# Whole 32-bit operands instead of split ones, in a cross-attention and soft mixture-of-experts kernel

## The diff under test

- The host lays out the inputs: the context comes transposed and padded, weights with the partition first, an expert's three pieces side by side (one DMA of 12 KB per partition), biases and gains as columns, rows already broadcast.
- Only the second element's keys and all values are still made from split operands. Every other product takes whole 32-bit operands, one `matmul` for three.
- Gate and up: the weights are stationary (128 x 128), the slots move (128 columns), so the hidden values come out transposed, the biases are added per partition by ScalarE and VectorE, and the hidden transposes and bias products are gone. Down is one 32-bit product per 128 rows.
- Attention's values are multiplied head by head into half of the array's columns.
- The weight ring has five places; no expert weight is touched by ScalarE, VectorE or GpSimd.
- The turns, and which of ScalarE and VectorE moves which result, are new lists; the products that keep the clock up are gone, ten warm-up transposes are left.

```diff
-RING = 3
+RING = 5
-        def project_hidden(e, w):
-            ...
-            pe.matmul(dst, pick[:, e:e + 1].to_broadcast([P, R]), bias_rows[:, w, :], start=True, stop=False)
-            product(dst, [
-                tuple(expert_slots(half, c, e) for half in (sl_hi, sl_lo))
-                + tuple(half[:, at, c * F:c * F + F] for half in (w_hi, w_lo)) for c in range(DC)], first=False
-            ).then_inc((s_gate_t, s_up_t)[w], 1)
+        def project_hidden(e, w):
+            ...
+            for f in range(FC):
+                for c in range(DC):
+                    first = w * PIECE + c * F + f * P
+                    mm = pe.matmul(dst[:, f * R:f * R + R], wraw[:, e % RING, first:first + P], expert_slots(c, e),
+                                   start=c == 0, stop=c == DC - 1)
+            mm.then_inc((s_gate_t, s_up_t)[w], 1)
-        def transpose_hidden(e):
-            ...
-            product(bank(DOWN_BANK)[:, 0:D], [
-                (hT_hi[:, e % 2, f, :], hT_lo[:, e % 2, f, :], w_hi[:, at, f * D:f * D + D], w_lo[:, at, f * D:f * D + D])
-                for f in range(FC)]).then_inc(s_dn_t, 1)
+            for f in range(FC):
+                first = 2 * PIECE + f * D
+                mm = pe.matmul(bank(DOWN_BANKS[e % 2])[:, 0:D], hid[:, e % 2, f, :], wraw[:, e % RING, first:first + D],
+                               start=f == 0, stop=f == FC - 1)
+            mm.then_inc(s_dn_t, 1)
+        def first_keys(c, i):
+            if i == 0:
+                pe.wait_ge(s_ctx_in[c], 16)
+                pe.wait_ge(s_k_in[c], 16)
+            dst = take_turn("k", 0, i) if c == 0 else turn_bank("k", 0, i)
+            mm = pe.matmul(dst[:, 0:MP], w_s[WK][:, c, i * P:i * P + P], cT[0][:, c, :], start=c == 0, stop=c == DC - 1)
+            ...
-            for i, (qh, kh) in enumerate(((qT_hi, kT_hi), (qT_hi, kT_lo), (qT_lo, kT_hi))):
-                for j in range(2):
-                    ...
+            for j in range(2):
+                head = slice(j * DH, j * DH + DH)
+                mm = pe.matmul(bank(first + j, N)[:, 0:MP], qT[head, pair, toks], kT[b][head, pair, :],
+                               start=True, stop=True)
+            for k in range(2):
+                for t in range(MT):
+                    for j in range(2):
+                        head = 4 * half + 2 * k + j
+                        mm = pe.matmul(dst[j * DH:j * DH + DH, k * N:k * N + N],
+                                       v[b][:, t, head * DH:head * DH + DH], probs_at(b, half)[:, t, 2 * k + j, :],
+                                       start=t == 0, stop=t == MT - 1)
+            for f in range(FC):
+                done = act.activation(gate[:, e % 2, f, :], bank(GATE_UP_BANKS[GATE])[:, f * R:f * R + R], ACT.Gelu,
+                                      bias=bias_of(e, GATE, f))
+            for f in range(FC):
+                done = dve.scalar_tensor_tensor(out=hid[:, e % 2, f, :], in0=bank(GATE_UP_BANKS[UP])[:, f * R:f * R + R],
+                                                scalar=bias_of(e, UP, f), in1=gate[:, e % 2, f, :],
+                                                op0=ALU.add, op1=ALU.mult)
-            expert_lo(e, DOWN)
```

More of the change, by code:

```diff
@@ L41 @@
 PIECE = 1024
-RING = 3
-PLACES = (0, 1, 2)
+RING = 5
+DOWN_RING = 3
 GATE, UP, DOWN = range(3)
-WQ, WK, WV, WO = range(4)
+WK, WV = range(2)
+WRAP = EP - 1
+COLS = 2 * DC + 1 + E * 2 * FC
+SBUF_START = 16512
+PLACE = 3 * PIECE * 4
 def need(eng, sem, value):
@@ L72, in build @@
[L72 to L78, removed]
+        build(nc, stack, x, ctxT, Wq, Wk, Wv, Wo, rows, cols_in, slot_embeds, experts, bd, out)
+def build(nc, stack, x, ctxT, Wq, Wk, Wv, Wo, rows, cols_in, slot_embeds, experts, bd, out):
@@ L80, in sem, with pair_of_sems, at @@
     def sem(name):
         return stack.enter_context(nc.semaphore(name))
+    def pair_of_sems(name):
+        return [sem(f"{name}{b}") for b in range(B)]
+    def at(name, shape, offset, dtype=F32):
+        return nc.alloc_sbuf_tensor_at(name, shape, dtype, offset=SBUF_START + offset)
     ps = stack.enter_context(nc.psum_tensor("banks", [P, 8, 512], F32))
[L88 to L96, removed]
@@ L133, in both @@
[L133 to L143, removed]
@@ new lines, in own @@
+    def own(name, shape, dtype=F32):
+        n = 4
+        for s in shape[1:]:
+            n *= s
+        return at(name, shape, room(n), dtype)
+    weights_at = room(RING * PLACE)
+    wraw = at("weights_raw", [P, RING, 3 * PIECE], weights_at)
+    down_at = room(DOWN_RING * 2 * PIECE * 4)
+    wd = at("down_halves", [P, DOWN_RING, 2, PIECE], down_at, F32R)
+    slots_at = room(DC * B * ES * 4)
+    slots = at("slots", [P, DC, EP, 2 * B, S], slots_at)
+    hidden_at = room(16384)
+    gate, hid = at("gate", [P, 2, FC, R], hidden_at), at("hidden", [P, 2, FC, R], hidden_at + 4096)
@@ new lines, in build @@
+    xn = at("xn", [N, B, D], place(2) + 6016)
+    xT = at("xT", [P, DC, B * N], place(2) + 8064)
+    probs = [at(f"probs{b}", [N, H, M], place(3 + b)) for b in range(B)]
+    ww = [at(f"w{w}_halves", [P, 2, DC, INNER], down_at + 8192 * w, F32R) for w in range(2)]
+    v = [at("v0", [MK, MT, INNER], down_at + 16384), own("v1", [MK, MT, INNER])]
+    pT = [at(f"pT{i}", [MK, MT, H // 2, N], slots_at + i * 5376) for i in range(3)]
+    cT_hi = [at(f"ctxT{b}_hi", [P, DC, MP], hidden_at + b * 6016, F32R) for b in range(B)]
@@ new lines, in build @@
+    cT_lo = [at(f"ctxT{b}_lo", [P, DC, MP], hidden_at + b * 6016 + 3008, F32R) for b in range(B)]
+    qT = at("qT", [P, IC, B * N], hidden_at + 12032)
+    kT = [own(f"kT{b}", [P, IC, MP]) for b in range(B)]
+    aT = [own(f"aT{b}", [P, IC, N]) for b in range(B)]
+    comb = own("logits_combine", [N, B, ES + S])
+    cmb = own("combineT", [P, B, EP, N])
+    seT = own("seT", [P, DC, ES])
+    dispT = [own(f"dispT{b}", [P, ST, N]) for b in range(B)]
+    disp_at = top[0]
+    disp = own("dispatch", [N, B, ES])
@@ new lines, in build @@
+    x_in = at("x_in", [N, B, D], disp_at + ES * 4)
+    eo = own("expert_out", [P, B, 3, D])
+    acc = own("acc", [N, B, D])
+    x2 = own("x2", [N, B, D])
+    x2T = own("x2T", [P, B, DC, N])
+    res = own("res", [N, D])
+    row_in = own("row_in", [N, 3, D])
+    bd_in = own("bd_in", [E, D])
+    cs = own("comb_sumT", [E, B, N])
+    comb_by_expert = own("comb_by_expert", [N, B, E])
+    ident = own("ident", [P, P])
+    col_in = own("col_in", [P, COLS])
+    gain = own("gain", [P, 2 * DC])
@@ new lines, in build @@
+    disp_inv = own("disp_inv", [P, B, ST])
+    se_stats, se_mv = own("se_stats", [P, ST, 6]), own("se_mv", [P, ST, 2])
+    se_veps, se_rstd = own("se_veps", [P, ST]), own("se_rstd", [P, ST])
+    se_shift = own("se_shift", [P, ST])
+    spare = own("spare", [P, 1])
+    bo_row, g_row, b_row = (row_in[:, i, :] for i in range(3))
+    s_ident, s_const = sem("ident_ready"), sem("const_ready")
+    s_ctx_in, s_k_in = [sem(f"ctx0_{c}_loaded") for c in range(DC)], [sem(f"Wk_{c}_loaded") for c in range(DC)]
@@ new lines, in _ @@
+        sp.wait_ge(s_made, max(turn("q", 0, 0), turn("q", 0, 1), turn("k", 0, 3)))
+        for w in (WK, WV):
+            sp.wait_ge(s_w_lo[w], 1)
+        load_expert(0)
+        for b in range(B):
+            sp.wait_ge(s_c_lo[b], 1)
+        load_expert(2)
+        sp.wait_ge(s_made, max(turn("p", 0, u) for u in range(2 * MT)))
+        load_expert(3)
+        sp.wait_ge(s_made, max(turn("p", 1, u) for u in range(2 * MT)))
+        load_expert(4)
+        sp.wait_ge(s_made, max([turn("e", 0, i) for i in range(4)] + [turn("o", b, 0) for b in range(B)]))
@@ L464, in project_v, with project_k @@
+        def project_k(i):
+            pe.wait_ge(s_c_lo[1], 1)
+            pe.wait_ge(s_w_lo[WK], 1)
+            cut = slice(i * P, i * P + P)
+            product(take_turn("k", 1, i)[:, 0:MP], [
+                (ww[WK][:, 0, c, cut], ww[WK][:, 1, c, cut], cT_hi[1][:, c, :], cT_lo[1][:, c, :]) for c in range(DC)]
+                ).then_inc(s_made, 1)
         def project_v(b, t):
-            pe.wait_ge(s_ctxT_lo, DC * (b + 1))
+            pe.wait_ge(s_c_lo[b], 1)
             pe.wait_ge(s_w_lo[WV], 1)
@@ L514, in route_logits @@
[L514 to L519 removed]
+                (cT_hi[b][:, c, keys], cT_lo[b][:, c, keys], ww[WV][:, 0, c, :], ww[WV][:, 1, c, :]) for c in range(DC)]
+                ).then_inc(s_made, 1)
@@ new lines, in transpose_embeddings, with transpose_probs @@
+        def transpose_embeddings(i):
+            c, half = i % 2, i // 2
+            pe.wait_ge(s_se_n, ST // 2 * (half + 1))
+            dst = take_turn("e", 0, i)
+            for t in range(4):
+                mm = pe.transpose(dst[:, t * P:t * P + P], se_in[:, 4 * half + t, c * P:c * P + P], ident[:])
+            mm.then_inc(s_made, 1)
+        def transpose_probs(b, u):
+            half, t = u // MT, u % MT
+            pe.wait_ge(s_probs[b], 4 * half + 4)
+            dst = take_turn("p", b, u)[0:MK]
+            for j in range(4):
```

(183 more changed lines are left out.)

1458 lines of the change are left out of this document (521 added, 937 removed), and 16 rows, old and new, of tables (ACT_MOVES, DVE_MOVES, TURNS).

## The program it belongs to

```python
x = x + xattn(layernorm(x), ctx)       # q, k, v projections, softmax, Wo, bo
h = layernorm(x)                       # then, inside the mixture of experts:
h = layernorm(h, norm_g, norm_b)
se = layernorm(slot_embeds, slot_g, slot_b) * scale
logits = einsum('bnd,esd->bnes', h, se)
dispatch = softmax(logits, axis=tokens)
combine  = softmax(logits, axis=experts and slots)
slots = einsum('bnd,bnes->besd', h, dispatch)
gate = gelu(slots @ Wg + bg);  up = slots @ Wu + bu
eout = (gate * up) @ Wd + bd
x = x + einsum('bns,bso->bno', combine, eout)
```

## Where the time went without the edit

| what | before |
|---|---|
| median of 3 runs | 203.06 us |
| profiled execution, slowest core | span 201.8 us |
| PE busy, PE weight loads busy | 173.3 us, 147.5 us |
| DVE, ACT, POOL busy | 136.9, 133.7, 110.0 us |
| PE busy from 0 to 110 us | 88.5 us |
| PE busy from 110 to 190 us | 79.75 us |
| chain that ended last | PE 64%, POOL 9%, DVE 9%, issue 7%, ACT 5%, DMA 4% |
| DMA | 30.27 MB, mean 150 GB/s |

### Its profile

How to read it: one execution, slowest core, us unless ns; L and a number is a source line. 1 busy time by engine, 2 the same in 40 slices (tenths; PEclk the granted TensorE clock), 3 DMA queues, 4 the chain that set the end, 5 groups by cost and what they waited for, 6 DMA issues and landing times.

```text
span 201.8 us, 3707 instructions; the slowest of 8 cores (198.3 to 201.8 us)
## 1 busy us (share of the span) xinstructions
PE 173.3 (86%) x1000; PEld 147.5 (73%) x1000; DVE 136.9 (68%) x238; ACT 133.7 (66%) x262; POOL 110.0 (55%) x107
## 2 busy tenths in 40 slices
PE   3159999993997966998889999999999999999942
PEld 3159977773897864674567888898888889898831
DVE  0061598774837845687986999967979887796433
ACT  0084537885839426678979698958988887886330
POOL 5047769999992536753435055561666666367100
PEclk9999999997579999699999999999999998999996
DMA  4379886003500196333330456779788899700001
GB/s 115 110 198 235 153 224 200 3 3 123 188 0 0 27 359 244 104 107 104 104 103 1 121 197 223 231 258 304 246 305 285 274 271 262 265 0 0 0 3 45
DMA packets 21543, 30.27 MB, mean 150 GB/s; under 512 B 1722, under 2 KB 12250, under 8 KB 21524
## 3 DMA queue, kind: packets, MB, share of 16 engines
q1 hardware_dynamic: 21252, 29.51, 47.6%
q10 hardware_dynamic: 272, 0.52, 1.0%
HBM read 29.80 MB, written 0.23 MB: 149 GB/s over the span
## 4 chain that ended last, share of the span: by engine, by line
PE 64%; POOL 9%; DVE 9%; issue 7%; ACT 5%; DMA 4%; ACTq 0%; DVEq 0%; POOLq 0%
PE banks L382 17%; PE banks L384 16%; PE banks L383 16%; DMA shared<-in_ctx 4%; POOL weights_raw L1397 4%; PE banks L636 4%; PE banks L648 4%; ACT weights_hi L716 2%; DVE weights_lo L979 2%; PE banks L481 2%; POOL weights_raw L1408 1%; PE banks L440 1%; PE banks L532 1%; POOL weights_lo L1373 1%; DVE shared L1134 1%
## 5 line engine op out<-in xcount | busy, mean ns | idle before, releaser
L1368 POOL TENSOR_TENSOR weights_lo<-weights_raw,weights_hi 128x512 fp32r<-128x512 f32 x44 | 65.0, 1498 | 57.0 <-ACT weights_hi L716 57.0
L716 ACT ACTIVATE weights_hi<-weights_raw 128x1024 fp32r<-128x1024 f32 (+1 forms) x53 | 53.6, 1038 | 2.9 <-PE banks L384 2.5
L979 DVE TENSOR_TENSOR keys_values_lo<-banks,keys_values_hi 64x256 fp32r<-64x256 f32 (+4 forms) x64 | 33.3, 531 | 25.2 <-ACT keys_values_hi L716 24.4
L716 ACT ACTIVATE keys_values_hi<-banks 64x256 fp32r<-64x256 f32 (+4 forms) x64 | 29.2, 469 | 28.9 <-PE banks L384 22.9
L979 DVE TENSOR_TENSOR weights_lo<-weights_raw,weights_hi 128x1024 fp32r<-128x1024 f32 (+1 forms) x27 | 35.8, 1326 | 1.7 <-ACT weights_hi L716 1.7
L384 PE MATMUL banks<-weights_hi,slots_lo 128*128 128x512 f32 x64 | 25.4, 397 | 0.0
L383 PE MATMUL banks<-weights_lo,slots_hi 128*128 128x512 f32 x64 | 25.4, 397 | 0.0
L382 PE MATMUL banks<-weights_hi,slots_hi 128*128 128x512 f32 x64 | 25.3, 396 | 0.0
L382 PE MATMUL banks<-weights_hi,keys_values_hi 128*128 128x256 f32 (+1 forms) x76 | 22.7, 298 | 1.7 <-DVE keys_values_lo L979 1.7
L384 PE MATMUL banks<-weights_hi,keys_values_lo 128*128 128x256 f32 (+1 forms) x76 | 22.2, 293 | 0.0
L383 PE MATMUL banks<-weights_lo,keys_values_hi 128*128 128x256 f32 (+1 forms) x76 | 22.1, 291 | 0.0
(11 more groups left out here) (163 smaller groups left out, 378.4 us busy)
## 6 DMA issues: line engine op xcount, KB each, us to landing
weights_raw<-in_L_ffn_Wg SPq DMA_DIRECT2D x16, 512.0 KB, 6.3
weights_raw<-in_L_ffn_Wu SPq DMA_DIRECT2D x16, 512.0 KB, 6.8
weights_raw<-in_L_ffn_Wd SPq DMA_DIRECT2D x16, 512.0 KB, 6.1
weights_raw<-in_L_ffn_slot_embeds SPq DMA_DIRECT2D x1, 1024.0 KB, 11.6
weights_raw<-in_L_xattn_Wk ACTq DMA_DIRECT2D x1, 512.0 KB, 7.8
weights_raw<-in_L_xattn_Wq SPq DMA_DIRECT2D x1, 512.0 KB, 5.5
weights_raw<-in_L_xattn_Wv SPq DMA_DIRECT2D x1, 512.0 KB, 7.0
weights_raw<-in_L_xattn_Wo SPq DMA_DIRECT2D x1, 512.0 KB, 9.5
```

The source lines that it names most:

```text
L716: return act.activation(dst, src, ACT.Copy, **kw)
L979: return dve.tensor_tensor(dst, src, raw(hi), ALU.subtract)
L1368: done = pool.tensor_tensor(w_lo[:, at, part], wraw[:, at, part], raw(w_hi[:, at, part]), ALU.subtract)
```

## Measured

Run time went down by 11.8%.

The changed kernel takes 178.42 us (178.35 to 179.84, 4 runs), the kernel before, on the same chip, 202.74 us (202.27 to 203.28, 4 runs). The ratio is 0.882, with a 95% interval of 0.879 to 0.886: 24 us are gone. Executions in which one die of the chip ran slower than the other are left out of all times here, so the first experiment rests on one execution (203.67 us), and those with the old order and with attention two heads wide on three each.

What follows compares the result with a forecast made beforehand. TensorE's own time was taken to bound the experts from 110 to 190 us, a chain of hops the part before. From 203 us, 24 off ahead of the experts and 9 added in the loop gave 188 us, range 168 to 214.

Steps and rivals of the forecast that it cites:

- Ahead of the experts: 24 us less: Part before the expert loop: earlier first key product, shorter chains and dropped products take a net of about 24 us off.
- Shorter chains recover some 12 us of idle and slow time: Ahead of the experts: one move replacing a rounding and a subtraction should recover some 12 us.
- It can start about 8 us earlier: First key product, at 15.00 us before: host-laid context and whole operands let it start about 8 us earlier.
- The 14 clock-keeping products go (3.8 us): Ahead of the experts: the 14 products that keep the clock up go, 3.8 us.
- Halved output columns of attention: Attention, ahead of the experts: the halved output columns go; no size of its own, inside the net 24 us.
- The expert loop: 9 us more: Sixteen experts: whole products at one pass more than the three split passes make the loop 9 us longer.
- the factor 4/3 on the pace of before: Expert loop: 4.5 us of split products per expert become 4.5 x 4/3 = 6.0 us, 9 us more over sixteen.
- a term put at nothing: Expert loop: TensorE was taken as busy without a gap from 110 to 190 us, so no lost time was priced.
- the likeliest case: Expert loop: a whole product costs four passes, 9 us more; at only three passes the loop would lose 15 us.
- The strongest other side: Gate and up: each of four passes pays 0.09 us, expert 8.1 us, kernel about 221 us; slower overall given 0.23.

Runs made afterwards that it cites:

- the first experiment: Kernel before with whole 32-bit operands in every product except keys and values projections, its layouts, orders and loop form kept; 203.67 us in one execution.

## Review

### Why the prediction was nearly right, and where it was not

The forecast was 188 us, range 168 to 214 us, faster with 0.74; the kernel took 178.42 us.

**The main cause.** The changed kernel is 24 us faster because the part ahead of the expert loop is 23.1 us shorter (the first expert product starts at 75.73 us instead of 98.85 us), while the loop, where TensorE is the bound, was kept from growing by its new form. Whole operands put alone into the kernel before started the experts 11.0 us earlier, at 87.89 us, but made the loop 11.3 us longer: 203.7 us, no gain. With the loop's new form as well (weights stationary, no bias products, no hidden transposes) the kernel took 191.96 us, 11.7 us less. The last 13.5 us come in the main from three parts, each undone by itself in the changed kernel: the first keys from whole operands, which start before anything is split (4.8 us), attention head by head in half of the array's columns (4.5 us), and the new orders (3.9 us). They sum to 13.2 us, and to 13.9 us with the 0.7 us of the clock-keeping products below; since each was undone alone, that the sum nearly closes is a sign that they act one after the other on one bound, not a proof of it. What the host layouts of the other inputs and the larger weight ring bring was not run by itself and stays open; if the parts do add up, little is left for it.

**Ahead of the experts: 24 us less.** This term was right in size, 23.1 us from the start to the first expert product. Its reasons were right in part. "Shorter chains recover some 12 us of idle and slow time": whole operands alone brought 11.0 us, and both kinds of lost time went. TensorE's waits from 20 us to the experts fell from 10.3 to 1.8 us, and its granted clock, 0.66 from 45 to 60 us and 0.96 from 60 to 98 us before, rose to 1.00 in both stretches. All eight cores of the kernel before spent 6.8 us or more between 20 and 98 us at a granted clock of 0.50 (1.2 GHz); with whole operands none did. "It can start about 8 us earlier": it starts 10.1 us earlier, but that is worth 4.8 us, since it runs into the wait for x. "The 14 clock-keeping products go (3.8 us)": taken out of the kernel with whole operands and the new loop form they gave 0.7 us, since waits stood under them. "Halved output columns of attention" was named without a size; it was worth 4.5 us. The new orders had no term of their own, and were worth 3.9 us. So two terms were too large by 3 us each, and two that had no price of their own made up for them: that the size came out right is in part luck.

**The expert loop: 9 us more.** This is the term that was mis-sized: from the first expert product to the last product's end the kernel now takes 97.7 us, where it took 99.9 us, so the stretch became 2.2 us shorter. Two steps failed.

The first is the factor 4/3 on the pace of before, four passes for three at the same price. A split pass of 512 columns took 0.23 us, three of them 0.69 us, and a whole product of 512 columns takes 3.50 / 4 = 0.875 us (57.22 to 60.72 us, four products of the routing logits), which is 1.27 times as much. So an expert, put at 6.0 us, takes 5.73 us, and sixteen of them grow by 16 x 0.28 = 4.5 us, not by 9. The four products, and the line that follows:

```profile
57.22 3.66 PE L440 MATMUL banks<-seT,x2T 128*112 128x512 f32 x8
60.72 0.55 PE L448 MATMUL banks<-ident,logits_combine 112*128 112x112 f32 x4
```

The second is a term put at nothing: the time that TensorE lost in that stretch of the kernel before. The forecast took it to be busy without a gap from 110 to 190 us, which is so to within 0.3 us, but the stretch is longer: in the whole of it TensorE waited 5.1 us, 3.7 us of them behind 192 us for VectorE's subtractions, ahead of the last expert's down products and of the last combine products (two of the lines below); now it waits 1.0 us. And its granted clock was 0.92 from 155 to 175 us, an estimated 20 x 0.08 = 1.6 us, where it is now 1.00 in the whole loop. These are 5.7 of the 6.7 us between the 4.5 us more for the experts and the 2.2 us less that were measured; the last 1 us was not taken apart. The lines, of the kernel before:

```profile
155.00:175.00 20.00, 20.00 (x119) 18.00 (x118) 16.37 (x21) 16.32 (x24) 10.51 (x8) 0.92 0.92 290
194.04 0.36 PE L382 MATMUL banks<-weights_hi,keys_values_hi 128*128 128x256 f32 x1 [1.70 <-DVE keys_values_lo L979]
197.73 0.34 PE L382 MATMUL banks<-keys_values_hi,combine_hi 128*112 128x256 f32 x1 [2.03 <-DVE keys_values_lo L979]
```

The clock's share is no gain of the change's own: four of the eight cores of the kernel before had the full clock in the loop, and there it took 98.4 to 98.7 us, about 1 us more than now.

That a whole product costs about four passes was taken as the likeliest case, and the time bears it out: 0.875 us for 512 columns is 4 x 0.219 us, passes a little shorter than the 0.23 us of a split product. The Trainium skill ("FP8 and Floating Point Precision", section TensorE Precision Notes) states four passes for true FP32, and the trace agrees with it in the pace; it records two matmuls for a product, each as long as two passes.

**The strongest other side.** It held that gate and up, with 128 columns per weight load, would pay a transpose's 0.09 us for each of four passes, and the kernel would end at 221 us. It fell: 16 products took 3.57 us, 0.223 us each, so 0.056 us for a pass. A whole product is recorded with two weight loads, not four, and one such record takes 0.112 us, near what a transpose with its one load takes.

### What to carry to other kernels

Price an operand's form in two places at once: where the engine that multiplies is the bound, by its passes, and where chains of small moves are the bound, by the hops and engine operations that go away; here the same edit gave 11 us in one stage and took 11 us in the next. Count with the waits what the granted clock lost beside them. In the stage that is bound by TensorE, look for what can be dropped rather than for what can be cheapened: bias products and transposes dropped from the loop were worth 11.7 us, output columns that nobody reads 4.5 us. An early start is worth only the work that is done before the next input must be waited for.

### What was not expected of the hardware

A whole product of 32-bit operands is recorded as two matmuls, each with a weight load, and a record takes as long as two passes: 0.216 us from start to start for 256 columns, where a pass of a split product took 0.12 us.

The normalisation of x moved from ScalarE to VectorE, and its first half took ten times as long as its second. VectorE and GpSimd in the changed kernel, from their timelines:

```profile
10.28 2.34 POOL L1111 TENSOR_TENSOR w_halves<-w_raw,w_halves 128x1024 fp32r<-128x1024 f32 x1
10.41 4.41 DVE L832 TENSOR_SCALAR xn<-x_in,meanvar,rstd 112x256 f32<-112x256 f32 x2 [0.97 <-POOL rstd L1098]
12.58 1.77 POOL L1107 TENSOR_TENSOR ctxT_lo<-ctxT,ctxT_hi 128x752 fp32r<-128x752 f32 x1
```

One of the two instructions of L832 took 4,085 ns, the other 401 ns, and the long one ends with GpSimd's second subtraction, at 14.4 us. It is what TensorE waits 3.70 us for at the start. The other cores of the same execution show that it goes with GpSimd's work. On core 0 the second subtraction starts at 13.53 us, after both moves, and they took 2.36 and 0.40 us, the first of them until the first subtraction ended. On core 3 each subtraction held one of the moves (2.37 and 2.03 us). The Trainium skill ("SBUF — State Buffer", section SBUF: two separate sides) says that VectorE in its two-port modes and GpSimd share a pair of ports that one of them holds for a whole instruction. The trace agrees with a hold, and on core 4, the slowest, it lasted over two instructions of GpSimd in a row; that the ports are the reason no run here shows, and none took the subtractions away.

The view prints a granted clock of 1.00 from 0 to 20 us in the kernel before, and yet its first split key products of 376 columns follow each other in 0.31 us, and from 21 us on in 0.17 us. That is the pace of half the clock (1.2 GHz) and then of the full one. The trace's record of the clock begins only at 20.9 us, and the view counts what lies before it as full. The same is seen in the changed kernel with the first keys split, where the record begins at 20.7 us: from 16.18 to 16.49 us one pass, from 20.98 to 21.15 us another. At the start, the pace from start to start tells the clock and the view doesn't.
